# Down tiles inside the last gate and up, and the last norms of a decoder layer on ScalarE

## The chip, the cores and the metric

The kernel runs on one core of one Trainium2 chip. The metric is the time of one execution in microseconds (us). All numbers on engines come from one profiled execution of the kernel before; TensorE, VectorE, ScalarE, GpSimd and the queue of SyncE (SP) run side by side and wait for each other by semaphores.

## What is computed

A decoder layer over 8 sequences of 256 tokens, 512 wide, in fp32:

```python
q = x @ wq.T                      # 32 heads of 128; k and v: 8 heads of 128
k = x @ wk.T
v = x @ wv.T
s = q @ k.T * scale               # causal, window of 64 tokens
o = softmax(s) @ v
x1 = layernorm(x + o @ wo.T)
Wg, Wu, Wd = dequant_nf4(...)     # 4 bit codes, one absmax per block of 64; width 1792
h = silu(x1 @ Wg.T) * (x1 @ Wu.T)
out = layernorm(x1 + h @ Wd.T)
```

## The kernel before

Every engine has a program written out by hand; the order of its instructions is the order of the code, and semaphores tie the engines together. To keep fp32 accuracy each operand is split in a high and a low part (ScalarE copies the high part, VectorE or GpSimd subtracts for the low part), and each product is three matmul passes of 128x512 (`PASSES`): high with high, high with low, low with high.

The work has three stages. First the values `v` and part of the q and k products. Then 64 attention steps (`STEPS`), one for each sequence and group of heads; step n runs the scores of n and n + 1, the context of n - 1 and the output projection of n - 2, two tiles each (`project_out`, `add_y`). Up to step 56 the q and k products (`product(p)`) are placed between them; such a step is `busy(n)`. Last the FFN: 28 steps (`FFN_STEPS` = 7 groups of hidden columns x 4 blocks of 512 tokens). FFN step s multiplies gate and up for two chunks c of 128 hidden columns (24 matmuls each, `GU` banks), then the down product of step s - 1, four token tiles of 6 matmuls each (`DOWN` banks). ScalarE does silu and the high parts of `hid`, VectorE the product of gate and up, the low parts, and the adds of `DOWN` into the accumulator `acc` or `acc0`.

The FFN weights are 84 chunks of codes (`CHUNKS`). For a chunk ScalarE makes eight pair values (`pair_values`), VectorE takes bits and merges in three selects (`take_bits`, `merge`), GpSimd multiplies and splits (`scale`), and SP parks the result in memory. `MID_STEPS` lists the attention steps that expand one chunk each: before the change 35 of them, the last one step 56, which is also the last busy step. The other 49 chunks are spread over the first 22 FFN steps (`ffn_chunks`), two or three to a step, three in steps 4, 8, 13, 17 and 21.

Two layer norms: `batch_stats` or `tile_stats` (statistics of a tile of 128 tokens), `variances`, a square root on ScalarE (`std`), `invert_std` on VectorE, then `norm(t)`. Tiles 0 to 7 of the first norm are done at the end of the attention: VectorE norms tiles 0 to 3 at the end of step 63 and 4 to 7 in step 64, TensorE turns them with an identity (`turn_x1`), and `split_x1` writes their parts, which the FFN's first matmul waits for (`x1_lo`). Of the second norm four tiles are done after each of the last FFN steps: VectorE norms two and GpSimd two of tiles 0 to 3, 4 to 7 and 8 to 11, and VectorE alone tiles 12 to 15, in two pairs (`last_norm`). SP then issues the output: three DMAs of 1 MB and two of 512 KB.

What decides the order around the change, in TensorE's program at the start of a step, where `y_before` stands for the last add that read the same bank:

```python
pe.wait_ge(o_lo, 2 * n + tt + 1)
if y_before(n, tt):

    pe.wait_ge(y_added, y_before(n, tt))
```

## Time and profile before

| | us |
|---|---|
| median of three runs | 1587.78 |
| lowest and highest | 1587.73, 1588.58 |
| the profiled execution's own time | 1587.08 |
| its span, first to last instruction | 1585.2 |
| TensorE busy in the span | 1556.6 |
| VectorE busy | 1155.9 |
| ScalarE busy | 1009.6 |
| GpSimd busy | 935.0 |

TensorE is busy for 98% of the span. The attention steps after the products end at 1114.27 us of the span, the FFN follows. TensorE's last matmul ends at 1574.98, and 10.2 us of the span come after it. The profiled execution is 1.9 us longer than its span, and 0.7 us below the median of the runs.

### The profile page before, as it was taken

The numbers are of one execution on the slowest core, as the hardware profiler recorded it, in microseconds if no ns is written. First come the engines' busy times: TensorE is split into PE (matmuls) and PEld (weight loads), VectorE is DVE, ScalarE is ACT, GpSimd is POOL, SyncE is SP. The second block draws the span as 40 slices with busy tenths as digits, with TensorE's granted clock in tenths as the row PEclk, the third lists the DMA queues.
The fourth block names the chain that finished last, engine by engine and source line by source line (L and its number), as shares of the span: only waits on it lengthen the run. The fifth ranks groups of instructions, "written<-read, shape, count | busy, mean of one in ns | idle before, by whom it ended". The sixth has DMA issues, their size and how long they took to land.

```text
span 1585.2 us, 25670 instructions
## 1 busy us (share of the span) xinstructions
PE 1556.6 (98%) x7792; PEld 1315.0 (83%) x7792; DVE 1155.9 (73%) x2663; ACT 1009.6 (64%) x2952; POOL 935.0 (59%) x978
## 2 busy tenths in 40 slices
PE   8999999999999999999999999999999999999997
PEld 6887888888888888888888888888888888888886
DVE  5535877787877788877778877777878777767536
ACT  5535877777777777877777877775545554554222
POOL 2645787887776787777787778672234333333212
PEclk9999999999999999999999999999999999999999
DMA  8887555655656656775655555463244242442202
GB/s 296 287 296 256 181 171 162 179 167 160 187 156 212 190 164 177 226 220 162 183 159 174 166 180 158 150 216 95 62 148 156 64 154 67 160 148 75 100 2 106
DMA packets 167593, 260.51 MB, mean 164 GB/s; under 512 B 15520, under 2 KB 124192, under 8 KB 167328
## 3 DMA queue, kind: packets, MB, share of 16 engines
q1 hardware_dynamic: 167456, 258.86, 51.7%
q8 instruction: 64, 1.05, 0.3%
q14 instruction: 73, 0.60, 0.1%
HBM read 169.67 MB, written 89.13 MB: 163 GB/s over the span
## 4 chain that ended last, share of the span: by engine, by line
PE 94%; DVE 2%; DMA 1%; POOL 1%; ACT 1%; issue 1%; SPq 0%; DVEq 0%; POOLq 0%; ACTq 0%
PE ps L696 23%; PE ps L763 21%; PE ps L841 19%; PE ps L860 9%; PE ps L674 6%; PE ps L744 5%; PE ps L711 5%; PE ps L731 3%; PE ps L713 2%; PE ps L780 0%; DVE acc L1135 0%; DMA wv_raw<-w_v 0%; POOL q_parts L1448 0%; DVE stats L1434 0%; DMA pair_value_mid<-xT 0%
## 5 line engine op out<-in xcount | busy, mean ns | idle before, releaser
L696 PE MATMUL ps<-xc,wc 128*128 128x512 f32 x1680 | 433.9, 395 | 3.7 <-ACT s_sb L871 3.3
L763 PE MATMUL ps<-wo_parts,o_parts 128*128 128x512 f32 x1536 | 371.8, 391 | 2.9 <-issue 2.9
L696 PEld LDWEIGHTS ps<-xc,wc 128*128 128x128 f32 x1680 | 305.1, 188 | 62.9 <-issue 5.1
L763 PEld LDWEIGHTS ps<-wo_parts,o_parts 128*128 128x128 f32 x1536 | 286.8, 188 | 64.7 <-issue 4.1
L841 PE MATMUL ps<-x_parts,ffn_w 128*128 128x512 f32 x1344 | 309.6, 389 | 0.0
L841 PEld LDWEIGHTS ps<-x_parts,ffn_w 128*128 128x128 f32 x1344 | 252.2, 188 | 52.2
L986 ACT ACTIVATE probs<-probs,neg_max 128x128 f32<-128x128 f32 x512 | 198.6, 392 | 50.7 <-DVE neg_max L1220 50.1
L1135 DVE TENSOR_TENSOR acc<-ps,acc 128x512 f32<-128x512 f32 x240 | 157.7, 681 | 64.8 <-PE ps L763 62.0
L1448 POOL TENSOR_TENSOR q_parts<-qk_raw,q_parts 128x512 fp32r<-128x512 f32 x128 | 176.1, 1381 | 17.2 <-ACT q_parts L871 17.1
L1448 POOL TENSOR_TENSOR pair_value_late<-pair_value_late,absmax_sb_late 128x256 f32<-128x256 f32 x49 | 36.2, 738 | 251.7 <-DVE pair_value_late L1205 251.7
L1448 POOL TENSOR_TENSOR wo_parts<-wo_raw,wo_parts 128x512 fp32r<-128x512 f32 x60 | 87.9, 1465 | 142.8 <-ACT wo_parts L871 142.8
L1448 POOL TENSOR_TENSOR probs<-probs,row_inv 128x512 f32<-128x512 f32 x128 | 138.4, 1084 | 39.4 <-DVE row_inv L1229 39.2
L1205 DVE COPY_PREDICATED pair_value_mid<-code_bits_mid,pair_value_mid 128x1024 f32<-128x1024 uint8 (+2 forms) x105 | 135.1, 1287 | 33.0 <-ACT pair_value_mid L955 30.6
L860 PE MATMUL ps<-ffn_w,hid 128*128 128x512 f32 x672 | 156.7, 389 | 0.0
L1099 ACT ACTIVATE silu_g<-ps 128x512 f32<-128x512 f32 x56 | 33.5, 598 | 190.6 <-PE ps L841 190.6
L860 PEld LDWEIGHTS ps<-ffn_w,hid 128*128 128x128 f32 x672 | 126.2, 188 | 26.2
L1205 DVE COPY_PREDICATED pair_value_late<-code_bits_late,pair_value_late 128x1024 f32<-128x1024 uint8 x147 | 129.5, 881 | 3.5
L711 PE MATMUL ps<-k_parts,q_parts 128*128 128x256 f32 x512 | 130.3, 332 | 1.8 <-POOL q_parts L1448 0.9
L955 ACT ACTIVATE pair_value_late<-code_bits_late 128x256 f32<-128x256 uint8 x392 | 124.9, 403 | 2.5 <-DVE code_bits_late L1191 2.5
L1220 DVE CUSTOM_DVE_ANT_0 probs<-ps,probs 128x128 f32<-128x128 f32 x512 | 118.3, 287 | 4.4
L871 ACT ACTIVATE s_sb<-ps 128x512 f32<-128x512 f32 x120 | 70.8, 590 | 71.2 <-PE ps L696 71.2
L1132 DVE TENSOR_TENSOR o_parts<-ps,o_parts 128x512 fp32r<-128x512 f32 x128 | 84.3, 686 | 41.4 <-ACT o_parts L871 41.2
(86 smaller groups left out, 2720.7 us busy)
## 6 DMA issues: line engine op xcount, KB each, us to landing
qk_scr<-c_sb SPq DMA_DIRECT2D x160, 256.0 KB, 3.6
qk_raw<-qk_scr SPq DMA_DIRECT2D x64, 640.0 KB, 4.4
v_parts<-v_scr SPq DMA_DIRECT2D x192, 128.0 KB, 2.9
ffn_w<-ffn_parts SPq DMA_DIRECT2D x21, 1024.0 KB, 8.8
w_raw<-w_units SPq DMA_DIRECT2D x40, 512.0 KB, 5.1
v_scr<-v_stage SPq DMA_DIRECT2D x32, 512.0 KB, 4.0
wo_raw<-w_o SPq DMA_DIRECT2D x60, 256.0 KB, 3.7
ffn_parts<-w_split_late SPq DMA_DIRECT2D x49, 256.0 KB, 2.7
```

What stands on the lines that cost most here:

```text
L674: mm = nc.tensor.matmul(V_BANK[i % 5], xv[:, j % 3, s, k, :], wv[:, vh, m, k, :], start=(k == 0 and n == 0), stop=(k == KT - 1 and n == 2))
L696: mm = nc.tensor.matmul(to, wc[:, slot, s, k, :], xc[:, slot, m, k, :], start=(slot in (0, 1, 3) and k == 0 and n == 0), stop=(k == 1 and ...
L711: nc.tensor.matmul(score[:, j, :, :], q_parts[:, HI, c, j, :], k_parts[n % 2][:, :, ws:ws + P], start=True, stop=False)
L763: mm = nc.tensor.matmul(y_bank(n, tt), o_half(n, tt)[:, s, h, :], wo_parts[:, (HQ * gq + h) % WO_RING, m, :], start=(h == 0 and k == 0), s ...
L841: mm = nc.tensor.matmul(GU[2 * c + kind], w[:, st_, i, col:col + P], xp[tb // 2][:, mv, k, (tb % 2) * 512:(tb % 2) * 512 + 512], start=(k ...
L860: mm = nc.tensor.matmul(DOWN[tt], hid[(s - 1) % 2][:, st_, c, tt * P:(tt + 1) * P], w[:, mv, 4 + c, :], start=(c == 0 and n == 0), stop=(c ...
L955: pair = nc.scalar.activation(ck.buffer("pair")[:, k, :], ck.buffer("bits")[:, 0, :], ACT.Copy, bias=base, scale=slope)
L986: e = nc.scalar.activation(at_, at_, ACT.Exp, bias=neg_max[:, c, j:j + 1], scale=-1.0, accum_out=row_sum[:, c, j:j + 1])
L1135: return nc.vector.tensor_tensor(dst, a, b, ALU.add)
L1205: nc.vector.copy_predicated(view[:, :, 0, :], ck.buffer("bits")[:, level:level + 1, :].broadcast_to([P, 8 >> level, CW]), view[:, :, 1 << ...
L1220: m = nc.vector.tensor_tensor_reduce(out=tile, in0=score[:, j, 0, :], in1=tile, scale=-SCALE, scalar=3.4e38, op0=ALU.add, op1=ALU.min, acc ...
L1448: return nc.gpsimd.tensor_tensor(dst, a, b, op)
```

## The change

Four edits.

1. `MID_STEPS` now also asks for `busy(n + 1)`, so step 56 no longer expands a chunk. There are 34 mid chunks and 50 late ones; FFN steps with three chunks are now 3, 7, 10, 14, 18 and 21.
2. At the end of the attention VectorE does `split_probs(63)` before the norms of tiles 0 to 3 and the statistics of batch 61, and in step 64 the norms of tiles 4 to 7 before the statistics of batch 62.
3. In the last FFN step with gate and up (s = 27) the down products of tiles 8 and 9 stand between the two chunks c of gate and up; the adds, the statistics and the parts of `hid` for the first chunk move with them on VectorE and ScalarE.
4. The final norm of tiles 8, 9, 12, 13 and 15 goes to ScalarE as one `Identity` activation with scale `rstd` and a bias `shift` = -mean x rstd, which VectorE computes in a small instruction (`shifts`, in the memory of `row_inv`). VectorE keeps tile 14, GpSimd tiles 10 and 11. The reciprocal for tiles 8 to 11 now stands behind the add of tile 12. SP's waits follow.

VectorE's program around step 56, before. `pair_value_mid` is the chunk, `acc<-ps,acc` the add of `project_out(54, 1)`, `mean_var` the variances of tiles 0 to 7, `pt_parts` the low parts of the turned probabilities:

```order
L1135 TENSOR_TENSOR c_sb<-ps,s_sb 128x512
L1205 COPY_PREDICATED pair_value_mid<-code_bits_mid,pair_value_mid 128x4x256
L1205 COPY_PREDICATED pair_value_mid<-code_bits_mid,pair_value_mid 128x2x256
L1205 COPY_PREDICATED pair_value_mid<-code_bits_mid,pair_value_mid 128x256
L1135 TENSOR_TENSOR acc<-ps,acc 128x512
L1264 BN_AGGR mean_var<-stats 128x2 x8
L1132 TENSOR_TENSOR pt_parts<-ps,pt_parts 128x512 x2
L1215 TENSOR_TENSOR probs<-ps,mask_sb 128x512
```

And after:

```order
L1166 TENSOR_TENSOR c_sb<-ps,s_sb 128x512
L1166 TENSOR_TENSOR acc<-ps,acc 128x512
L1295 BN_AGGR mean_var<-stats 128x2 x8
L1163 TENSOR_TENSOR pt_parts<-ps,pt_parts 128x512 x2
L1246 TENSOR_TENSOR probs<-ps,mask_sb 128x512
```

The three selects of the chunk no longer stand ahead of the add.

VectorE's program at the end of step 63 and in step 64, before. `rstd` is the reciprocal for tiles 0 to 7, `acc<-acc,mean_var,rstd` a norm, `x_parts` the low parts of the turned tiles that the FFN reads:

```order
L1270 RECIPROCAL rstd<-rstd 128x8
L1274 TENSOR_SCALAR acc<-acc,mean_var,rstd 128x512 x4
L1257 BN_STATS stats<-acc 128x6 x2
L1132 TENSOR_TENSOR pt_parts<-ps,pt_parts 128x512 x2
L1135 TENSOR_TENSOR acc<-ps,acc 128x512
L1132 TENSOR_TENSOR o_parts<-ps,o_parts 128x2x4x64
L1132 TENSOR_TENSOR x_parts<-ps,x_parts 128x4x128 x4
L1135 TENSOR_TENSOR acc<-ps,acc 128x512
L1132 TENSOR_TENSOR o_parts<-ps,o_parts 128x2x4x64
L1257 BN_STATS stats<-acc 128x6 x2
L1274 TENSOR_SCALAR acc<-acc,mean_var,rstd 128x512 x4
L1135 TENSOR_TENSOR acc<-ps,acc 128x512
```

And after:

```order
L1301 RECIPROCAL rstd<-rstd 128x8
L1163 TENSOR_TENSOR pt_parts<-ps,pt_parts 128x512 x2
L1305 TENSOR_SCALAR acc<-acc,mean_var,rstd 128x512 x4
L1288 BN_STATS stats<-acc 128x6 x2
L1166 TENSOR_TENSOR acc<-ps,acc 128x512
L1163 TENSOR_TENSOR o_parts<-ps,o_parts 128x2x4x64
L1163 TENSOR_TENSOR x_parts<-ps,x_parts 128x4x128 x4
L1166 TENSOR_TENSOR acc<-ps,acc 128x512
L1163 TENSOR_TENSOR o_parts<-ps,o_parts 128x2x4x64
L1305 TENSOR_SCALAR acc<-acc,mean_var,rstd 128x512 x4
L1288 BN_STATS stats<-acc 128x6 x2
L1166 TENSOR_TENSOR acc<-ps,acc 128x512
```

The low parts of the probabilities stand first, and the second four norms stand ahead of the statistics.

TensorE's last rows, before, L841 being gate and up and L860 down:

```order
L860 MATMUL ps<-ffn_w,hid 128x512 x24
L841 MATMUL ps<-x_parts,ffn_w 128x512 x48
L860 MATMUL ps<-ffn_w,hid 128x512 x24
L841 MATMUL ps<-x_parts,ffn_w 128x512 x48
L860 MATMUL ps<-ffn_w,hid 128x512 x48
L154 UNCONDITIONAL_BRANCH
```

And after (L864 and L844):

```order
L864 MATMUL ps<-x_parts,ffn_w 128x512 x48
L844 MATMUL ps<-ffn_w,hid 128x512 x24
L864 MATMUL ps<-x_parts,ffn_w 128x512 x24
L844 MATMUL ps<-ffn_w,hid 128x512 x12
L864 MATMUL ps<-x_parts,ffn_w 128x512 x24
L844 MATMUL ps<-ffn_w,hid 128x512 x36
L154 UNCONDITIONAL_BRANCH
```

Twelve of the 24 down matmuls of step 27 moved ahead of the second 24 of gate and up.

VectorE's program from the last products of gate and up (`hid_f`) to the reciprocal of tiles 8 to 11 and the norms behind it, before:

```order
L1387 TENSOR_TENSOR hid_f<-ps,silu_g 128x512 x2
L1132 TENSOR_TENSOR hid<-hid_f,hid 128x512 x2
L1135 TENSOR_TENSOR acc<-ps,acc 128x512 x2
L1434 BN_STATS stats<-acc 128x6
L1135 TENSOR_TENSOR acc<-ps,acc 128x512
L1434 BN_STATS stats<-acc 128x6
L1135 TENSOR_TENSOR acc<-ps,acc 128x512
L1434 BN_STATS stats<-acc 128x6 x2
L1264 BN_AGGR mean_var<-stats 128x2 x4
L1270 RECIPROCAL rstd<-rstd 128x4
L1274 TENSOR_SCALAR acc<-acc,mean_var,rstd 128x512 x2
L1135 TENSOR_TENSOR acc<-ps,acc 128x512 x2
```

And after, `row_inv<-mean_var,rstd` being the shifts:

```order
L1420 TENSOR_TENSOR hid_f<-ps,silu_g 128x512
L1166 TENSOR_TENSOR acc<-ps,acc 128x512 x2
L1479 BN_STATS stats<-acc 128x6 x2
L1163 TENSOR_TENSOR hid<-hid_f,hid 128x512
L1420 TENSOR_TENSOR hid_f<-ps,silu_g 128x512
L1163 TENSOR_TENSOR hid<-hid_f,hid 128x512
L1166 TENSOR_TENSOR acc<-ps,acc 128x512 x2
L1479 BN_STATS stats<-acc 128x6 x2
L1295 BN_AGGR mean_var<-stats 128x2 x4
L1166 TENSOR_TENSOR acc<-ps,acc 128x512
L1301 RECIPROCAL rstd<-rstd 128x4
L1493 SCALAR_TENSOR_TENSOR row_inv<-mean_var,rstd 128x4
```

Two adds and two statistics moved ahead of the second product, and the add of tile 12 ahead of the reciprocal; two norms are gone from VectorE.

```diff
--- before.py
+++ after.py
@@ -113,7 +113,7 @@
 SWITCH_STEPS = [n_ for n_, i_ in PLACED if SLOTS * SWITCH - 1 <= PLACED[n_, i_] <= SLOTS * (SWITCH + 1)]
-MID_STEPS = [n_ for n_ in range(2, STEPS) if busy(n_) and n_ % 3 != 1 and not min(SWITCH_STEPS) <= n_ <= max(SWITCH_STEPS) + 1]
+MID_STEPS = [n_ for n_ in range(2, STEPS) if busy(n_) and busy(n_ + 1) and n_ % 3 != 1 and not min(SWITCH_STEPS) <= n_ <= max(SWITCH_STEPS) + 1]
 MID_CHUNK = {n_: f_ for f_, n_ in enumerate(MID_STEPS)}
@@ -179,6 +179,8 @@
         row_sum, row_inv = sb("row_sum", [P, 2, NB]), sb("row_inv", [P, 2, NB])
+
+        shift = row_inv[:, :, :].rearrange("p c j -> p (c j)")
         stats, mean_var, rstd = sb("stats", [P, TT, 6]), sb("mean_var", [P, TT, 2]), sb("rstd", [P, TT])
@@ -292,6 +294,7 @@
             sem("out_normed"), sem("out_normed_too"), sem("last_normed"), sem("out_stored"))
+        shift_done, act_normed = sem("shift_done"), sem("act_normed")
         eps_set = sem("eps_set")
@@ -652,10 +655,14 @@
                 if hi_ <= TT - 4:
-                    sp.wait_ge(out_normed, hi_ // 2)
+                    sp.wait_ge(out_normed, min(hi_ // 2, 4))
                     sp.wait_ge(out_normed_too, hi_ // 2)
+                    if hi_ == TT - 4:
+                        sp.wait_ge(act_normed, 2)
                 else:
-                    sp.wait_ge(last_normed, hi_ - (TT - 4))
+                    sp.wait_ge(act_normed, 4 if hi_ < TT else 5)
+                    if hi_ == TT:
+                        sp.wait_ge(last_normed, 1)
                 tiles = acc0[:, lo_:hi_, :] if hi_ <= TT // 2 else acc[:, lo_ - TT // 2:hi_ - TT // 2, :]
@@ -823,6 +830,22 @@
+            def down(s, tiles):
+
+                w = ffn_w[(s - 1) // TB % 2]
+                if s == 1:
+                    pe.wait_ge(x1_lo, TT)
+                pe.wait_ge(hid_lo, 2 * (s - 1) + 2)
+                for tt in tiles:
+                    if s > 1:
+                        pe.wait_ge(out_added, 4 * (s - 2) + tt + 1)
+                    for c in range(2):
+                        for n, (st_, mv) in enumerate(PASSES):
+                            mm = nc.tensor.matmul(DOWN[tt], hid[(s - 1) % 2][:, st_, c, tt * P:(tt + 1) * P],
+                                                  w[:, mv, 4 + c, :], start=(c == 0 and n == 0),
+                                                  stop=(c == 1 and n == 2))
+                    mm.then_inc(down_done, 1)
+
             def ffn(s):
@@ -846,21 +869,13 @@
                                     turn_x1(t)
-                if s > 0:
-                    mg, tb = divmod(s - 1, TB)
-                    w = ffn_w[mg % 2]
-                    if s == 1:
-                        pe.wait_ge(x1_lo, TT)
-                    pe.wait_ge(hid_lo, 2 * (s - 1) + 2)
-                    for tt in range(4):
-                        if s > 1:
-                            pe.wait_ge(out_added, 4 * (s - 2) + tt + 1)
-                        for c in range(2):
-                            for n, (st_, mv) in enumerate(PASSES):
-                                mm = nc.tensor.matmul(DOWN[tt], hid[(s - 1) % 2][:, st_, c, tt * P:(tt + 1) * P],
-                                                      w[:, mv, 4 + c, :], start=(c == 0 and n == 0),
-                                                      stop=(c == 1 and n == 2))
-                        mm.then_inc(down_done, 1)
+                        if s == FFN_STEPS - 1 and c == 0:
+
+                            down(s, range(2))
+                if s == FFN_STEPS - 1:
+                    down(s, range(2, 4))
+                elif s > 0:
+                    down(s, range(4))
@@ -1097,6 +1112,8 @@
                         nc.scalar.activation(silu_g[:, c, :], GU[2 * c], ACT.Silu).then_inc(silu_done, 1)
+                        if s == FFN_STEPS - 1 and c == 0:
+                            split_hid(s, 0)
                         if s == 0 and c == 0:
@@ -1108,9 +1125,8 @@
                             split_x1(t)
-                    for c in range(2):
-                        act.wait_ge(hid_ready, 2 * s + c + 1)
-                        copy(hid[s % 2][:, HI, c, :], hid_f[:, c, :]).then_inc(hid_hi, 1)
+                    for c in range(1 if s == FFN_STEPS - 1 else 0, 2):
+                        split_hid(s, c)
                     for f in chunks[1:]:
@@ -1118,10 +1134,25 @@
                     std(FINAL + tb)
+                    if tb == TB - 2:
+                        norms(FINAL + tb, range(8, 10))
                     if tb == TB - 1:
+                        norms(FINAL + tb, range(12, 14))
                         std(FINAL + 1 + tb)
+                        norms(FINAL + 1 + tb, range(15, 16))
...
             GU = bank[0:4]
+
+            def split_hid(s, c):
+                act.wait_ge(hid_ready, 2 * s + c + 1)
+                copy(hid[s % 2][:, HI, c, :], hid_f[:, c, :]).then_inc(hid_hi, 1)
+
+            def norms(n, tiles):
+                act.wait_ge(shift_done, n - FINAL - 1)
+                for t in tiles:
+                    nc.scalar.activation(acc_tile(t), acc_tile(t), ACT.Identity, bias=shift[:, t - 8:t - 7],
+                                         scale=rstd[:, t:t + 1]).then_inc(act_normed, 1)
+
             pack(MID)
@@ -1318,6 +1349,10 @@
                     split_probs(n - 1)
+                if n == STEPS:
+                    for t in range(4):
+                        norm(t).then_inc(x1_normed, 1)
+                    batch_stats(n - 3)
                 if n < STEPS:
@@ -1362,13 +1397,11 @@
                         invert_std(0)
-                        for t in range(4):
-                            norm(t).then_inc(x1_normed, 1)
-                if (n - 2) // BPT == 2 * G - 1:
-                    batch_stats(n - 2)
                 if n == STEPS:
...
                         norm(t).then_inc(x1_normed, 1)
+                if (n - 2) // BPT == 2 * G - 1 and n != STEPS - 1:
+                    batch_stats(n - 2)
                 if n == STEPS - 8:
@@ -1385,6 +1418,12 @@
                         nc.vector.tensor_tensor(hid_f[:, c, :], GU[2 * c + 1], silu_g[:, c, :], ALU.mult).then_inc(hid_ready, 1)
+                        if s == FFN_STEPS - 1 and c == 0:
+                            add_down(s, 0)
+                            add_down(s, 1)
+                            tile_stats(s, (s - 1) % TB, 0)
+                            tile_stats(s, (s - 1) % TB, 1)
+                            split_hid(s, 0)
                         if s == 0 and c == 0:
@@ -1396,9 +1435,8 @@
                             split_x1(t)
-                    for c in range(2):
-                        dve.wait_ge(hid_hi, 2 * s + c + 1)
-                        low(hid[s % 2][:, LO, c, :], hid_f[:, c, :], hid[s % 2][:, HI, c, :]).then_inc(hid_lo, 1)
+                    for c in range(1 if s == FFN_STEPS - 1 else 0, 2):
+                        split_hid(s, c)
                     for f in chunks[1:]:
@@ -1406,26 +1444,33 @@
                     final = s - 1 >= FFN_STEPS - TB
-                    for tt in range(4):
-                        dve.wait_ge(down_done, 4 * (s - 1) + tt + 1)
-                        row = acc_tile(tb * 4 + tt)
-                        add(row, DOWN[tt], row).then_inc(out_added, 1)
-                        if final and tt > 0:
+                    ahead = 2 if s == FFN_STEPS - 1 else 0
+                    for tt in range(ahead, 4):
+                        add_down(s, tt)
+                        if s == FFN_STEPS and tt == 0:
+                            invert_std(FINAL + tb - 1)
+                            shifts(FINAL + tb - 1)
+                        if final and tt > ahead:
                             tile_stats(s, tb, tt - 1)
...
                         if final and tb == TB - 1 and tt == 3:
-                            last_norm(FINAL + tb)
+                            invert_std(FINAL + tb)
+                            shifts(FINAL + tb)
                     if final:
                         tile_stats(s, tb, 3)
-                        if tb < TB - 1:
+                        if tb < TB - 2:
                             variances(FINAL + tb)
...
                                 norm(t).then_inc(out_normed, 1)
+                        elif tb == TB - 2:
+                            variances(FINAL + tb)
                         else:
                             variances(FINAL + 1 + tb)
-                            last_norm(FINAL + 1 + tb)
+                            invert_std(FINAL + 1 + tb)
+                            shifts(FINAL + 1 + tb)
+                            norm(TT - 2).then_inc(last_normed, 1)
@@ -1433,10 +1478,20 @@
-            def last_norm(n):
-                invert_std(n)
-                for t in range(*NORM_RANGES[n]):
-                    norm(t).then_inc(last_normed, 1)
+            def add_down(s, tt):
+                dve.wait_ge(down_done, 4 * (s - 1) + tt + 1)
+                row = acc_tile((s - 1) % TB * 4 + tt)
+                add(row, DOWN[tt], row).then_inc(out_added, 1)
+
+            def split_hid(s, c):
+                dve.wait_ge(hid_hi, 2 * s + c + 1)
+                low(hid[s % 2][:, LO, c, :], hid_f[:, c, :], hid[s % 2][:, HI, c, :]).then_inc(hid_lo, 1)
+
+            def shifts(n):
+
+                lo_, hi_ = NORM_RANGES[n]
+                nc.vector.scalar_tensor_tensor(shift[:, lo_ - 8:hi_ - 8], mean_var[:, lo_:hi_, 0:1].rearrange("p t a -> p (t a)"),
+                                               -1.0, rstd[:, lo_:hi_], ALU.mult, ALU.mult).then_inc(shift_done, 1)
```

## Rows read from the trace of the kernel before

**Rows 1.** The page, part 1: busy us, share of the span, instructions.
```profile
PE 1556.6 (98%) x7792; PEld 1315.0 (83%) x7792; DVE 1155.9 (73%) x2663; ACT 1009.6 (64%) x2952; POOL 935.0 (59%) x978
```

**Rows 2.** Timeline, TensorE, step 56: start, us, instruction, idle before.
```profile
1023.99 2.89 PE L763 MATMUL ps<-wo_parts,o_parts 128*128 128x512 f32 x12
...
1028.40 0.22 PE L713 MATMUL ps<-k_parts,q_parts 128*128 128x128 f32 x1
1030.16 3.00 PE L763 MATMUL ps<-wo_parts,o_parts 128*128 128x512 f32 x12 [1.54 <-issue]
```

**Rows 3.** Timeline, VectorE, the same stretch.
```profile
1025.56 3.92 DVE L1205 COPY_PREDICATED pair_value_mid<-code_bits_mid,pair_value_mid 128x1024 f32<-128x1024 uint8 x3 [0.20 <-ACT pair_value_mid L955]
1029.38 0.68 DVE L1135 TENSOR_TENSOR acc<-ps,acc 128x512 f32<-128x512 f32 x1
```

**Rows 4.** Timeline, TensorE, end of the attention and start of the FFN.
```profile
1095.84 3.00 PE L763 MATMUL ps<-wo_parts,o_parts 128*128 128x512 f32 x12
1100.44 1.66 PE L744 MATMUL ps<-pt_parts,v_parts 128*128 128x512 f32 x9 [1.60 <-issue]
...
1103.60 5.73 PE L763 MATMUL ps<-wo_parts,o_parts 128*128 128x512 f32 x24
1109.63 2.03 PE L780 MATMUL ps<-ident,acc 128*128 128x128 f32 x16 [0.30 <-DVE acc L1274]
...
1114.27 8.12 PE L841 MATMUL ps<-x_parts,ffn_w 128*128 128x512 f32 x35
```

**Rows 5.** Timeline, VectorE, the same stretch.
```profile
1096.64 1.92 DVE L1274 TENSOR_SCALAR acc<-acc,mean_var,rstd 128x512 f32<-128x512 f32 x4
1098.47 1.28 DVE L1257 BATCH_NORM_STATS2 stats<-acc 128x6 f32<-128x512 f32 x2
1099.67 1.27 DVE L1132 TENSOR_TENSOR pt_parts<-ps,pt_parts 128x512 fp32r<-128x512 f32 x2
...
1106.65 0.69 DVE L1135 TENSOR_TENSOR acc<-ps,acc 128x512 f32<-128x512 f32 x1 [0.96 <-PE ps L763]
...
1111.46 2.48 DVE L1132 TENSOR_TENSOR x_parts<-ps,x_parts 128x512 fp32r<-128x512 f32 x4
```

**Rows 6.** Timeline, TensorE, the last 40 us.
```profile
1553.06 11.04 PE L841 MATMUL ps<-x_parts,ffn_w 128*128 128x512 f32 x48
1563.94 11.04 PE L860 MATMUL ps<-ffn_w,hid 128*128 128x512 f32 x48
```

**Rows 7.** Timeline, VectorE, the last 25 us.
```profile
1565.38 1.48 DVE L1132 TENSOR_TENSOR hid<-hid_f,hid 128x512 fp32r<-128x512 f32 x2
...
1572.41 0.18 DVE L1270 RECIPROCAL rstd<-rstd 128x4 f32<-128x4 f32 x1 [0.36 <-ACT rstd L1009]
...
1580.99 1.00 DVE L1274 TENSOR_SCALAR acc<-acc,mean_var,rstd 128x512 f32<-128x512 f32 x2
```

**Rows 8.** GpSimd's norms of tiles 10 and 11: ns min/median/max, first and last start.
```profile
L1584 POOL TENSOR_SCALAR acc<-acc,mean_var,rstd x2: 2068/2208/2347, 1572.7 to 1575.0; 128x512 f32<-128x512 f32 x2
```

**Rows 9.** SP's queue, the first and the last of the last three output DMAs.
```profile
1577.16 0.37 SPq L660 DMA_DIRECT2D out<-acc  x1
...
1582.02 0.37 SPq L660 DMA_DIRECT2D out<-acc  x1
```

**Rows 10.** The line that issues the output: us from issue to landing.
```profile
DMA to landing us min/median/max: 2.8/4.2/4.2
```

**Rows 11.** Stretches: us, busy PE, PEld, DVE, ACT, POOL, PEclk, DMA share, GB/s.
```profile
1259.30:1275.60 16.30, 16.30 (x73) 13.52 (x72) 14.90 (x20) 10.11 (x30) 8.43 (x9) 1.00 0.30 97
...
1580.00:1581.00 1.00, 0.00 (x0) 0.00 (x0) 0.57 (x5) 0.29 (x1) 0.00 (x0) 0.50 1.05 383
```

**Rows 12.** The page, part 5, costliest groups: exponentials; merges of late chunks.
```profile
L986 ACT ACTIVATE probs<-probs,neg_max 128x128 f32<-128x128 f32 x512 | 198.6, 392 | 50.7 <-DVE neg_max L1220 50.1
...
L1205 DVE COPY_PREDICATED pair_value_late<-code_bits_late,pair_value_late 128x1024 f32<-128x1024 uint8 x147 | 129.5, 881 | 3.5
```

**Rows 13.** Groups on ScalarE by shape, the last 39 us: copies of 512 columns.
```profile
L871 ACT ACTIVATE hid<-hid_f 128x512 fp32r<-128x512 f32 x4 | 2.5, 629 | 0.5 <-DVE hid_f L1387 0.5
```

## The prediction

> **What bounds the kernel now.** I read the page's busy times first: TensorE is busy for 1556.6 of 1585.2 us [rows 1], so only its waits, its start and what follows its last matmul can be worth anything. A waits view by engine and stretch then gives three waits after step 56 of the attention, and none in the whole FFN. The timelines of two engines at these places name the cause. Ends of matmuls are printed 0.16 beyond the next one's start (1553.06 + 11.04 = 1564.10 against 1563.94 [rows 6]); a real wait is the idle time plus 0.16.
>
> First wait [rows 2, 3]: `project_out(55, 0)` starts at 1030.16 after 1.54 idle. It needs the bank that `add_y(54, 1)` reads, and VectorE does that add only at 1029.38, behind the three merges of step 56's chunk (3.92 us from 1025.56). Second and third [rows 4, 5]: `context(63)` starts at 1100.44 after 1.60 idle, as the low parts of the probabilities (1099.67) stand behind four norms and two statistics; the transposes of tiles 4 to 7 start at 1109.63 after 0.30 idle, behind two statistics and the first norm.
>
> Last the tail [rows 6 to 11]: TensorE ends at 1574.98 and VectorE's last norm at 1581.99. But three output DMAs follow closely: 1 MB issued at 1577.16, when GpSimd has normed tiles 10 and 11, then two of half a MB, the last at 1582.02. In between the 16 DMA engines are at 1.05 of their time and 383 GB/s, that is, full.
>
> **The chunk out of step 56.** With the merges gone, `add_y(54, 1)` waits only for its product: started at 1023.99, plus 3.05 (as from 1103.60 to the add at 1106.65 [rows 4, 5]) is 1027.04. From such an add to TensorE's start is 0.78 (1029.38 to 1030.16), so 1027.8, ahead of the 1028.46 at which TensorE is free. The wait goes whole: 1.54 + 0.16 = **1.7 us**. Next late would be the low parts of `probs(56)`: VectorE has them by about 1029.4, and `context(56)` asks at 1031.3. The park of chunk 33 moves one step earlier on SP's queue, ahead of a load of values that waits for a context of the same step anyway; chunk codes and absmax loads of that step go.
>
> The chunk comes back in the FFN as a fiftieth chunk in 22 steps, six steps with three chunks instead of five. A stretch of 16.3 us with the work of a three-chunk step holds 14.90 us of VectorE, 10.11 of ScalarE and 8.43 of GpSimd under a TensorE that is busy throughout [rows 11]. I cost it at 0; uncovered, one chunk is 3 x 0.88 = 2.6 us of VectorE's merges [rows 12].
>
> **Low parts ahead of norms.** `context(63)` can start 1.60 + 0.16 = 1.76 sooner, at 1098.68, if the first low part is there: VectorE ends its reciprocal at about 1096.6 and the first low part at 1097.3. The four norms then run from 1097.9 to 1099.7, and the first transpose asks at about 1100.2. `project_out(62, 1)` starts at 1103.60 - 1.76 = 1101.84, its add at 1104.89. VectorE comes to that add at about 1104.5, so the chain goes on from TensorE, not from VectorE's queue. Tiles 4 to 7's norms now precede the two statistics of batch 62, so their transposes no longer wait 0.30 + 0.16 = 0.46: TensorE would be ready for the FFN 1.76 + 0.46 = 2.22 earlier, at 1112.05. But the FFN also needs the low parts of x1, and there VectorE runs without a gap: from the add at 1106.65 to the end of 1111.46 + 2.48 = 1113.94 are 7.29 us of the same work in another order. From 1104.89 that ends at 1112.18, and the FFN starts at about 1112.25 instead of 1114.27: **2.0 us**. The bounds are 1.76 (nothing of the third wait) and 2.22.
>
> **The tail.** Twelve down matmuls go ahead of the second gate and up, so that product is ready 12/48 x 10.88 = 2.72 later [rows 6]. That costs the second low part of `hid` 2.72: 1566.78 becomes 1569.50, and the down products of the last four tiles, which TensorE could start at 1569.38, start some 0.2 late. In return VectorE has two adds and two statistics behind it. What remains before the reciprocal for tiles 8 to 11 is two adds and two statistics (2.4), the aggregates (0.4) and, newly, the add of tile 12 (0.6): 1572.9 instead of 1572.41 [rows 7], **0.5 later**. GpSimd, which norms tiles 10 and 11, starts with it. Its first norm took 2.347, beside two VectorE norms, the second 2.068, beside adds and statistics: 4.4 in all [rows 8]; VectorE's two norms go to ScalarE, so I take 2 x 2.07 = 4.14. GpSimd ends 0.5 - 0.27 = 0.23 later, at 1577.3, and the 1 MB DMA goes out at 1577.4.
>
> The Trainium skill bears on this ("SBUF — State Buffer", § Who interferes with whom): VectorE and GpSimd share a port pair under an exclusive lock, and a VectorE `tensor_scalar` may take it. The two durations agree. Without that rule GpSimd would keep its 4.4, and the sum would be 0.3 smaller.
>
> From there VectorE has no norms but the one of tile 14. Adds and statistics at 0.6 each bring the scale and shift of tiles 12 and 13 at about 1577.4. ScalarE's norm is an operation that the trace doesn't show: between a 512 column copy, 0.63, and four times a 128 column exponential with a bias from memory, 4 x 0.39 = 1.57 [rows 12, 13]; nearest is the copy, same columns. Two such norms, then square root, reciprocal, shift and one more norm give the last tile at about 1579.9, **2.1 sooner** than 1581.99. With 0.63 nothing of it counts but a part, since the DMAs are full: 1 MB landed 4.2 after issue, half a MB 2.8 [rows 10], so each half MB in a row costs 1.4. From 1577.4: 1581.6, 1583.0, 1584.4. Before, the last landed at 1582.02 + 2.8 = 1584.82. That is **0.4 us**. It holds while the last DMA is issued by about 1581.6; three norms stand in a row, so the norm may cost (1581.6 - 1579.9)/3 more, up to 1.2 us. At 1.57 the last norm ends at 1582.9 and the tail is 0.9 longer than before. A norm can't gain below 0.63, as it reads and writes as much as the copy.
>
> The Trainium skill ("ScalarE: Activation LUTs", § What ACT_TABLE_LOAD costs) has a fixed part, 0.833 ns per column and some 93 ns for each per-partition operand, as an estimate 0.80 us here; by it the tail's 0.4 stands. Its § Rules for kernel authors would keep multiply and add on VectorE, which speaks against the move; no row times such a norm yet.
>
> **The sum.** 1.7 + 2.0 + 0.4 = 4.1 us. The profiled execution took 1587.08 (span 1585.2) and would take 1583.0; it lay 0.7 under the median of the runs, 1587.78, which is what the forecast starts from: **1583.7**, by its own terms 1583.0 to 1584.4.
>
> **Rivals.** (a) The tail is bound by the last norm, not by the DMAs: its 2.1 count in full, 5.8 in all, **1582.0**. The issue to landing times and the 383 GB/s speak against it: 10 in 100. (b) Low parts first doesn't help, as VectorE is the bound there: its norms, now behind the low parts, hold up the transposes, and the 2.0 go: **1585.7**. Against it: VectorE sat idle 0.96 right before the add at 1106.65, and its first norm has 1.7 to the first transpose. For it: after the change hardly any idle time is left there. 16. (c) ScalarE's norm costs 1.57: 1.7 + 2.0 - 0.9 = 2.8, **1585.0**; 7. (d) Slower: the sixth three-chunk step, and shorter distances between them (three steps instead of four), let VectorE fall behind. In such a stretch 16.3 - 14.9 = 1.4 us are left. If merges there cost what step 56's did, 3.92 instead of 2.6 for a chunk, three chunks add 3.9, TensorE waits 2.5 in each of six steps, 15 in all: **1598.7**. It decides once the adds of a step end after TensorE's next down matmuls ask for their banks. Five such steps ran without a wait: 4.
>
> **Chances.** The forecast has 63. A measurement of this kernel can tell about 0.2%, 3.2 us, from no change: faster is below 1584.6. That is nearly all of the forecast and (a): 70. Within: a rest of the forecast, (b) and (c): 26. Slower: 4. The range from 1582.5 to 1585.7 leaves out (a) and (d), 14.
>
> **What would show it.** TensorE without idle time before `project_out(55, 0)`, before `context(63)` and before the transposes; the FFN's first matmul at about 1110.6 (3.7 earlier), its last then within 0.3 of where that puts it; no waits between. In the tail the reciprocal for tiles 8 to 11 about 0.5 later against TensorE's own time, GpSimd's norms 2.07 each, ScalarE's 0.6 to 0.8, the last norm well ahead, and DMAs without a gap. A gap between the last two DMAs, or GpSimd's norms slower beside ScalarE's, would make the tail term wrong; any new wait of TensorE before the FFN the second.

## The result and the profile after

| | before | after |
|---|---|---|
| median of 20 runs each, us | 1587.86 | 1583.64 |
| lowest and highest | 1585.93, 1589.22 | 1581.41, 1585.85 |
| span of the profiled execution | 1585.20 | 1581.19 |

The ratio after to before is 0.9974, with a 95% interval from 0.9968 to 0.9980: 4.2 us less, give or take 1.0. The forecast was 1583.7.

Both programs can be cut at the same four places, each a start of TensorE's: the product before `project_out(55, 0)`, `project_out(55, 0)` itself, the FFN's first matmul, and the last gate and up. The table is the differences between the starts in the rows; it is used for every run below, as it leaves out what happens before step 56. The end of the span is taken from the trace to 0.01 us, where the page prints 0.1.

| us between | before | after | difference |
|---|---|---|---|
| the two products around step 56 | 6.17 | 4.49 | -1.68 |
| then to the FFN | 84.11 | 82.07 | -2.04 |
| FFN up to its last gate and up | 438.79 | 438.88 | +0.09 |
| then to the end of the span | 32.14 | 31.61 | -0.53 |

TensorE's waits after 900 us, where the kernel before had three ([rows 2, 4]), by what released them (total, times, longest):

```profile
PE ps L864 <- DVE x_parts L1163: 0.3, 1, 0.3
```

Timeline of TensorE, step 56 (answers to [rows 2]). The second product follows the scores without idle time:

```profile
1024.14 2.89 PE L770 MATMUL ps<-wo_parts,o_parts 128*128 128x512 f32 x12
...
1028.57 0.22 PE L720 MATMUL ps<-k_parts,q_parts 128*128 128x128 f32 x1
1028.63 2.98 PE L770 MATMUL ps<-wo_parts,o_parts 128*128 128x512 f32 x12
1031.45 0.84 PE L751 MATMUL ps<-pt_parts,v_parts 128*128 128x512 f32 x3
```

VectorE in the same stretch ([rows 3]). Where three merges stood ahead of the add, it is now VectorE that waits, 1.56 for the product:

```profile
1027.08 0.69 DVE L1166 TENSOR_TENSOR acc<-ps,acc 128x512 f32<-128x512 f32 x1 [1.56 <-PE ps L770]
...
1028.23 1.26 DVE L1163 TENSOR_TENSOR pt_parts<-ps,pt_parts 128x512 fp32r<-128x512 f32 x2
```

TensorE at the end of the attention ([rows 4]). Neither `context(63)` (line 751) nor the second set of transposes (line 787) has an idle time; 0.25 is left ahead of the FFN:

```profile
1094.33 3.00 PE L770 MATMUL ps<-wo_parts,o_parts 128*128 128x512 f32 x12
1097.16 1.56 PE L751 MATMUL ps<-pt_parts,v_parts 128*128 128x512 f32 x9
...
1105.79 1.91 PE L787 MATMUL ps<-ident,acc 128*128 128x128 f32 x16
1107.46 2.99 PE L770 MATMUL ps<-wo_parts,o_parts 128*128 128x512 f32 x12
1110.70 8.45 PE L864 MATMUL ps<-x_parts,ffn_w 128*128 128x512 f32 x36 [0.25 <-DVE x_parts L1163]
```

VectorE there ([rows 5]). The low parts of the probabilities come first; from the add at 1103.27 it runs without a gap to the low parts of x1, which end at 1110.56:

```profile
1095.26 1.29 DVE L1163 TENSOR_TENSOR pt_parts<-ps,pt_parts 128x512 fp32r<-128x512 f32 x2 [0.21 <-ACT pt_parts L886]
1096.46 1.91 DVE L1305 TENSOR_SCALAR acc<-acc,mean_var,rstd 128x512 f32<-128x512 f32 x4
...
1103.27 0.69 DVE L1166 TENSOR_TENSOR acc<-ps,acc 128x512 f32<-128x512 f32 x1
...
1106.30 1.28 DVE L1288 BATCH_NORM_STATS2 stats<-acc 128x6 f32<-128x512 f32 x2
...
1108.09 2.47 DVE L1163 TENSOR_TENSOR x_parts<-ps,x_parts 128x512 fp32r<-128x512 f32 x4
```

The end, TensorE ([rows 6]), VectorE ([rows 7]), ScalarE's norms and GpSimd's, all from the timeline. The reciprocal comes 19.81 after the start of the last gate and up; before it was 1572.41 - 1553.06 = 19.35:

```profile
1549.58 5.60 PE L864 MATMUL ps<-x_parts,ffn_w 128*128 128x512 f32 x24
...
1563.18 8.70 PE L844 MATMUL ps<-ffn_w,hid 128*128 128x512 f32 x36
...
1569.39 0.17 DVE L1301 RECIPROCAL rstd<-rstd 128x4 f32<-128x4 f32 x1
...
1569.66 4.14 POOL L1639 TENSOR_SCALAR acc<-acc,mean_var,rstd 128x512 f32<-128x512 f32 x2 [12.36 <-DVE rstd L1301]
...
1569.79 1.52 ACT L1153 ACTIVATE acc<-acc,row_inv,rstd 128x512 f32<-128x512 f32 x2 [0.56 <-DVE row_inv L1493]
...
1576.03 0.81 ACT L1153 ACTIVATE acc<-acc,row_inv,rstd 128x512 f32<-128x512 f32 x1 [0.43 <-DVE row_inv L1493]
```

The line that issues the output, its last two DMAs: us from issue to landing ([rows 10]). The last one is issued at 1576.9 and takes 3.9:

```profile
DMA to landing us min/median/max: 3.9/4.0/4.1
```

Stretches of the last microseconds ([rows 11] for the columns). From 1576 to 1580 the DMA engines are at 1.03 and 1.01 of their time, at 380 GB/s and more, with no gap:

```profile
1574.00:1576.00 2.00, 0.00 (x0) 0.00 (x0) 1.05 (x6) 1.60 (x3) 0.00 (x0) 0.81 0.61 236
1576.00:1578.00 2.00, 0.00 (x0) 0.00 (x0) 0.46 (x1) 0.81 (x1) 0.00 (x0) 0.50 1.03 380
1578.00:1580.00 2.00, 0.00 (x0) 0.00 (x0) 0.00 (x0) 0.00 (x0) 0.00 (x0) 0.50 1.01 383
```

### The profile page after: what moved, and what is told of

Its sections match the earlier page's. It is cut to its first block, busy times and chain, and to the rows that moved or that the text cites. A ratio compares the mean times of both kernels' runs of the same rounds, so it can differ in the third digit from the quotient of the medians.

```text
span 1581.2 us, 25675 instructions
## 1 busy us (share of the span) xinstructions
PE 1556.1 (98%) x7792; PEld 1314.5 (83%) x7792; DVE 1155.8 (73%) x2661; ACT 1013.4 (64%) x2957; POOL 936.3 (59%) x978
## 4 chain that ended last, share of the span: by engine, by line
PE 94%; DVE 2%; DMA 2%; ACT 1%; POOL 1%; issue 1%; SPq 0%; POOLq 0%; ACTq 0%; DVEq 0%
PE ps L703 23%; PE ps L770 21%; PE ps L864 19%; PE ps L844 9%; PE ps L681 6%; PE ps L751 5%; PE ps L718 5%; PE ps L738 3%; PE ps L720 2%; DMA qk_raw<-qk_scr 1%; DMA wv_raw<-w_v 0%; DVE acc L1166 0%; DMA pair_value_mid<-xT 0%; PE ps L787 0%; POOL q_parts L1503 0%
## 5 line engine op out<-in xcount | busy, mean ns | idle before, releaser
L864 PE MATMUL ps<-x_parts,ffn_w 128*128 128x512 f32 x1344 | 309.9, 389 | 0.3 <-DVE x_parts L1163 0.3
L864 PEld LDWEIGHTS ps<-x_parts,ffn_w 128*128 128x128 f32 x1344 | 252.0, 188 | 52.9 <-issue 0.6
L844 PE MATMUL ps<-ffn_w,hid 128*128 128x512 f32 x672 | 157.2, 389 | 0.1
L1236 DVE COPY_PREDICATED pair_value_mid<-code_bits_mid,pair_value_mid 128x1024 f32<-128x1024 uint8 (+2 forms) x102 | 131.5, 1289 | 32.7 <-ACT pair_value_mid L970 30.3
L844 PEld LDWEIGHTS ps<-ffn_w,hid 128*128 128x128 f32 x672 | 126.0, 188 | 26.7 <-DVE hid L1163 0.5
```

What stands on the lines that cost most here:

```text
L844: mm = nc.tensor.matmul(DOWN[tt], hid[(s - 1) % 2][:, st_, c, tt * P:(tt + 1) * P], w[:, mv, 4 + c, :], start=(c == 0 and n == 0), stop=(c ...
L864: mm = nc.tensor.matmul(GU[2 * c + kind], w[:, st_, i, col:col + P], xp[tb // 2][:, mv, k, (tb % 2) * 512:(tb % 2) * 512 + 512], start=(k ...
L1236: nc.vector.copy_predicated(view[:, :, 0, :], ck.buffer("bits")[:, level:level + 1, :].broadcast_to([P, 8 >> level, CW]), view[:, :, 1 << ...
```

## The experiments

Single executions of a kernel scatter by 1 to 2 us to either side, so each kernel is read in two ways: the ratio to the kernel before, run beside it on the same chip, and the four stretches of its one profile. The stretches repeat to some 0.05 from kernel to kernel where nothing was changed; a ratio alone can't tell a part of half a microsecond from nothing.

| kernel | median (before beside it) | ratio, 95% interval | step 56 | to the FFN | FFN | end |
|---|---|---|---|---|---|---|
| before | | | 6.17 | 84.11 | 438.79 | 32.14 |
| after | 1583.64 (1587.86) | 0.9974 [0.9968, 0.9980] | 4.49 | 82.07 | 438.88 | 31.61 |
| chunk only | 1586.29 (1587.79) | 0.9989 [0.9980, 0.9998] | 4.47 | 84.06 | 438.76 | 32.15 |
| low parts only | 1586.53 (1587.79) | 0.9990 [0.9981, 0.9999] | 6.18 | 82.08 | 438.89 | 32.15 |
| tail only | 1586.62 (1587.79) | 0.9996 [0.9987, 1.0006] | 6.19 | 84.06 | 438.79 | 31.62 |
| down tiles not moved | 1582.83 (1587.79) | 0.9970 [0.9958, 0.9981] | 4.47 | 82.05 | 438.90 | 31.29 |
| 1 MB DMA in two | 1582.20 (1587.19) | 0.9971 [0.9962, 0.9980] | 4.48 | 82.06 | 438.88 | 30.50 |
| ScalarE slower | 1583.18 (1587.19) | 0.9977 [0.9967, 0.9987] | 4.47 | 82.05 | 438.86 | 31.83 |
| 28 chunks early | 1587.62 (1587.19) | 1.0004 [0.9995, 1.0013] | 4.48 | 82.08 | 444.23 | 31.62 |
| three edits | 1581.13 (1587.19) | 0.9962 [0.9949, 0.9974] | 4.47 | 81.62 | 438.77 | 30.17 |
| 31 chunks early | 1583.40 (1587.22) | 0.9977 [0.9967, 0.9986] | 4.48 | 82.04 | 439.09 | 31.62 |
| last DMA by tile | 1581.31 (1587.22) | 0.9964 [0.9952, 0.9977] | 4.49 | 81.63 | 438.77 | 30.04 |
| tile 13 on VectorE | 1580.86 (1587.22) | 0.9958 [0.9946, 0.9971] | 4.48 | 81.64 | 438.77 | 29.84 |
| 28 chunks, one swapped | 1587.30 (1586.65) | 1.0009 [0.9999, 1.0018] | 4.47 | 82.05 | 444.57 | 31.62 |

### The three parts alone

The chunk out of step 56, in the kernel before:

```diff
-MID_STEPS = [n_ for n_ in range(2, STEPS) if busy(n_) and n_ % 3 != 1 ...
+MID_STEPS = [n_ for n_ in range(2, STEPS) if busy(n_) and busy(n_ + 1) and n_ % 3 != 1 ...
```

> The kernel before with one edit: step 56 expands no chunk. Nothing is left out. The theory (the wait of project_out(55, 0) was all that the chunk cost, and the FFN hides the fiftieth chunk) says 1.7 us less than before, all of it between steps 54 and 57, and an FFN of 438.8 us as before. The rival (the chunk only moves its price, 2.6 us of merges, into the FFN) says 0.9 us more than before, with a wait in one of the FFN steps with three chunks.

Measured: step 56's stretch is 1.70 shorter, the others are within 0.05 of before. So the theory holds, and the chunk costs nothing in the FFN. The span of this profile is 1585.2, as before's, because 1.77 were lost earlier, in a part that the edit doesn't touch: the first product of the table starts at 1025.76, not at 1023.99. That loss is told under what was not expected.

The low parts ahead of the norms, in the kernel before:

```diff
+                if n == STEPS:
+                    for t in range(4):
+                        norm(t).then_inc(x1_normed, 1)
+                    batch_stats(n - 3)
...
                         invert_std(0)
-                        for t in range(4):
-                            norm(t).then_inc(x1_normed, 1)
-                if (n - 2) // BPT == 2 * G - 1:
-                    batch_stats(n - 2)
                 if n == STEPS:
                     for t in range(4, 8):
                         norm(t).then_inc(x1_normed, 1)
+                if (n - 2) // BPT == 2 * G - 1 and n != STEPS - 1:
+                    batch_stats(n - 2)
```

> The kernel before with one edit: in step 64 VectorE writes the low parts of the probabilities ahead of the norms of tiles 0 to 7 and the last statistics. Nothing is left out. The theory (VectorE's 7.29 us from the add of project_out(62, 1) to the last low part of x1 set the FFN's start) says 2.0 us less than before, with a wait of some 0.3 us left before the FFN. The rival (VectorE is the bound throughout, its order doesn't matter) says 0; the rival that the two waits simply vanish says 2.22 and no wait left.

Measured: 2.03 less up to the FFN, and this wait left, TensorE's only one after step 56:

```profile
1114.05 4.13 PE L841 MATMUL ps<-x_parts,ffn_w 128*128 128x512 f32 x17 [0.27 <-DVE x_parts L1132]
```

So VectorE's chain sets the FFN's start, not the sum of the two waits. The FFN's own stretch is 0.10 longer: its first 36 matmuls take 8.45, where they took 8.35.

The changes of the tail alone: the kernel after the change with the two edits above undone.

> The kernel before with the changes of the last two FFN steps and of the tail, without the moved chunk and without the moved low parts. Nothing is left out. The theory (the output DMAs are full from the 1 MB one on, which starts when GpSimd has normed tiles 10 and 11) says 0.4 to 0.6 us less than before, although the last norm ends 1.7 us sooner. The rival (the last norm sets the end) says 1.7 us less.

Measured: 0.52 less from the last gate and up to the end, while the last norm ends 1.7 sooner. The parts add up: 1.70, 2.03 less the 0.10, and 0.52 make 4.15; the four stretches of the whole change make 4.16, its medians 4.22. Of this kernel the ratio alone shows nothing, as its interval holds 1.

### What the down tiles are worth

The kernel after the change, with `down` of the last step but one in one piece again:

```diff
-                        if s == FFN_STEPS - 1 and c == 0:
-
-                            down(s, range(2))
-                if s == FFN_STEPS - 1:
-                    down(s, range(2, 4))
-                elif s > 0:
-                    down(s, range(4))
+                if s > 0:
+                    down(s, range(4))
```

> The kernel after the change with one part undone: the down tiles of the last but one step are not moved ahead of the last gate and up; the five norms stay on ScalarE. Nothing is left out. The theory (the end goes by GpSimd's norms and the DMAs behind them; the move makes the second low part of the hidden values 2.72 us later and clears two adds and two statistics from VectorE) says that the two nearly cancel: between 0.3 us less and 0.3 us more than the changed kernel, with the reciprocal for tiles 8 to 11 within 0.5 us. The rival (the move is what makes the tail shorter) says at least 0.6 us more than the changed kernel.

Measured: the end is 0.33 shorter than after the change, just outside what was expected. The reciprocal for tiles 8 to 11 comes 19.47 after the start of the last gate and up instead of 19.81, and GpSimd's norms and the DMAs behind it move with it. In both kernels VectorE runs without a gap from the last low part of `hid` to this reciprocal. With the tiles moved that low part ends 2.72 later, and two adds and two statistics fewer stand behind it, which are worth 2.4. The down product has a stall inside too, as the weight loads in the timeline of after show; but VectorE waits for none of its results, so the stall is not what makes the reciprocal late:

```profile
1566.15 5.31 PEld L844 LDWEIGHTS ps<-ffn_w,hid 128*128 128x128 f32 x24 [0.51 <-DVE hid L1163]
```

So edit 4, the norms on ScalarE, carries the tail's gain: 0.86 without the moved down tiles, 0.53 with them.

### What bounds the end

The output DMA of tiles 8 to 11 as two:

```diff
+        OUT_RANGES = [(0, 4), (4, 8), (8, 10), (10, 12), (12, 14), (14, 16)]
...
+                elif hi_ == 10:
+                    sp.wait_ge(act_normed, 2)
+                elif hi_ == 12:
+                    sp.wait_ge(out_normed_too, 6)
```

> The kernel after the change with the 1 MB output DMA of tiles 8 to 11 issued as two of half a MB: tiles 8 and 9 when ScalarE has normed them (about 1571.5), tiles 10 and 11 when GpSimd has (1573.8). Nothing is left out. The theory (the last two DMAs queue behind the 1 MB one; the last landed 3.9 after its issue) says that the last now lands 2.8 after its issue, as one with nothing ahead of it did in the kernel before, so the end comes 1.0 to 1.1 us sooner against the start of the last gate and up. The rival (3.9 is the latency of such a DMA, and the last norm sets the end) says 0.

Measured: 1.11 less at the end. The last norm is where it was (27.26 after the last gate and up), but each of the last four DMAs now lands 2.8 after its issue:

```profile
L670 SPq DMA_DIRECT2D out<-acc x4: 372/372/373, 1569.9 to 1575.4; - x4
...
DMA to landing us min/median/max: 2.8/2.8/2.8
```

So in the changed kernel the queued transfers set the end. The Trainium skill ("SBUF — State Buffer", § Summary: rules for kernel authors) wants one DMA and not several where the transfer is the bound; here two were 1.11 faster, since the first was issued 2.5 before the second's data was there (1569.87 and 1572.36).

ScalarE slower ahead of the last norm:

```diff
                         std(FINAL + 1 + tb)
+                        copy(silu_g[:, :, :], hid_f[:, :, :])
+                        copy(hid[0][:, HI, :, :], hid_f[:, :, :])
                         norms(FINAL + 1 + tb, range(15, 16))
```

> The kernel after the change with two more copies of 1024 columns on ScalarE ahead of the norm of tile 15, some 2.1 us of work; they write buffers that nobody reads any more. It stands for a slow ScalarE norm. The theory (the DMAs give the last norm 1.1 us of room, the 3.9 from issue to landing against 2.8) says 1.0 us more than the changed kernel. The rival (the last norm sets the end) says 2.1 more; the rival that it is nowhere near the end says 0.

Measured: 0.22 more. ScalarE's timeline of this kernel, from the last square root on:

```profile
1574.31 0.28 ACT L1024 ACTIVATE rstd<-mean_var,eps_sb 128x2 f32<-128x2 f32 x1
1574.49 1.04 ACT L886 ACTIVATE silu_g<-hid_f 128x1024 f32<-128x1024 f32 x1
1575.44 1.04 ACT L886 ACTIVATE hid<-hid_f 128x1024 fp32r<-128x1024 f32 x1
1576.39 0.80 ACT L1155 ACTIVATE acc<-acc,row_inv,rstd 128x512 f32<-128x512 f32 x1
```

From the start of the square root to that of the norm it is 2.08 here, where it was 0.71 after the change, 0.43 of it idle. The last norm ends at 1577.19, 28.62 after the last gate and up instead of 27.26: 1.36 later, not 2.1. The end moved by 0.22, so 1.14 of room was there, against the 1.1 of the theory. What the expectation had wrong was how far the copies push the norm, not the room.

### Where a fiftieth chunk would cost

Of the chunks, 28 stay in the attention, where the changed kernel has 34 and the kernel before 35. That is six more in the FFN than after the change; the expectation counts seven, from before:

```diff
-... <= max(SWITCH_STEPS) + 1]
+... <= max(SWITCH_STEPS) + 1][:28]
```

> The kernel after the change with seven more chunks taken out of the attention steps: the last steps of the list expand none, and 56 chunks stand in the first 22 FFN steps, 12 of them with three chunks. Nothing is left out. The theory (a three-chunk step is hidden with 1.4 us to spare on VectorE) says an FFN of 438.8 us as before, no wait in it, and no change of the whole time but what the attention gains, which has no wait left to lose: within 0.5 us of the changed kernel. The rival (d) of the prediction (three-chunk steps in close order make VectorE late) says a wait of up to 2.5 us in each three-chunk step, up to 30 us.

Measured: the FFN takes 5.35 longer than after the change, and the theory falls; but of the 12 three-chunk steps two brought a wait, not each as rival (d) has it. TensorE waits 0.69 in step 4 and 2.40 in step 11, which with the 0.16 of each are 3.4. Behind the second wait the clock was granted at 0.79 on average over 8 us, and the 24 down matmuls there take 7.31, where the others take 5.60: 1.71 more. Some 0.2 is left. The timeline of this kernel shows SP's queue, ScalarE, VectorE and TensorE; the last line is the stretch after the wait (busy TensorE, PEclk, DMA share, GB/s):

```profile
1280.54 1.90 SPq L554 DMA_DIRECT2D ffn_w<-ffn_parts  x3
...
1282.48 1.60 SPq L427 DMA_DIRECT2D code_sb_late<-codes  x1
...
1293.62 0.42 ACT L886 ACTIVATE code_u_late<-code_sb_late 128x256 uint8<-128x256 uint8 x1 [4.44 <-DMA code_sb_late<-codes]
...
1294.08 0.43 DVE L1222 TENSOR_TENSOR code_bits_late<-code_u_late,bit_of 128x256 int32<-128x256 int32 x1 [6.07 <-ACT code_u_late L886]
...
1302.28 4.11 PE L844 MATMUL ps<-ffn_w,hid 128*128 128x512 f32 x10 [2.40 <-DVE acc L1166]
...
1302.00:1310.00 8.00, 7.72 (x27) 0.79 0.45 130
```

The codes issued at 1282.48 stand right behind 3 MB of the next group's weights. From issue to landing they took 11.1, where 3.0 is the median of this line in the FFN. ScalarE has the codes only at 1293.6, and VectorE sits idle for 6.07 until their copy is there. The first wait stands behind such a late load too: ScalarE waited 4.67 for codes up to 1163.97, and step 3 has three chunks. Late codes alone cost nothing. ScalarE waited 4.70 and 5.17 for them in the FFN of the kernel before, and 4.48 once more in this one, and TensorE didn't wait.

With 31 chunks in the attention, three fewer than after the change (the expectation's four are again from before), nine steps have three, none adjacent:

> The kernel after the change with four more chunks taken out of the attention steps (31 there, 53 in the FFN, nine three-chunk steps). The run with 28 had its two waits in the FFN, 3.1 us, near the steps where three-chunk steps follow each other closely: the longer one, 2.4, behind the only two that stand next to each other. Here none are adjacent, five pairs are two steps apart. Nothing is left out. The theory (a three-chunk step leaves VectorE 1.4 us and a two-chunk step some more, so only adjacent ones run out of it) says no wait over 0.3 us in the FFN and 438.8 us for it. The rival (two steps apart is already too close) says waits of 0.7 us or more.

Measured: 439.09, no wait of TensorE behind its first matmul. The 0.21 over after the change is in steps 19 to 21, of which 19 and 21 have three chunks, behind late codes once more (5.53 up to 1424.77). With 28 again, and the third chunk of step 10 in step 8:

```diff
+    first, end = first + (s in (9, 10)), end + (s in (8, 9))
```

> The kernel with 28 chunks in the attention steps, with one chunk moved: the third chunk of FFN step 10 goes to step 8, so steps 7, 8 and 9 have three chunks each and step 10, in which SP loads 3 MB of the next group's weights, has two. Nothing is left out. The theory (what made TensorE wait 2.4 us in step 11 was a load of codes of the chunks, 4.4 us late behind the 3 MB, together with a three-chunk step next to it; VectorE alone keeps up) says the wait of 2.4 and the low clock behind it go, and the FFN takes 439.5 to 440.5 us instead of 444.2. The rival (adjacent three-chunk steps make VectorE late by themselves) says waits of over 1 us in steps 8 to 10, and 444 us or more.

Measured: the wait of 2.40 and the low clock behind it are gone, as the theory had it, but the FFN takes 444.57. TensorE waits six times, 3.8 in all, in steps 4 (0.78), 7 (0.17) and 8 to 11, each time for the adds of the step before (TensorE's timeline, steps 8 to 11):

```profile
1251.71 5.72 PE L845 MATMUL ps<-ffn_w,hid 128*128 128x512 f32 x24 [0.75 <-DVE acc L1167]
1269.02 5.69 PE L845 MATMUL ps<-ffn_w,hid 128*128 128x512 f32 x24 [0.71 <-DVE acc L1167]
1286.36 5.69 PE L845 MATMUL ps<-ffn_w,hid 128*128 128x512 f32 x24 [0.77 <-DVE acc L1167]
1303.52 5.72 PE L845 MATMUL ps<-ffn_w,hid 128*128 128x512 f32 x24 [0.60 <-DVE acc L1167]
```

The starts are 17.31, 17.34 and 17.16 apart instead of 16.3. VectorE is busy for 15.16 of the first 17.31, and idle where it waits for ScalarE's copy of the codes; ScalarE in turn waits for GpSimd's split of a chunk (their timelines):

```profile
1260.82 0.42 DVE L1223 TENSOR_TENSOR code_bits_late<-code_u_late,bit_of 128x256 int32<-128x256 int32 x1 [1.52 <-ACT code_u_late L887]
...
1267.30 2.56 ACT L971 ACTIVATE pair_value_late<-code_bits_late 128x256 f32<-128x256 uint8 x8 [2.67 <-POOL w_split_late L1504]
```

So the rival was right in the total and nearly in the place, though no wait reached its 1 us, and my theory, by which the rest of the FFN would be free, fell. The six waits are of two kinds. Those of steps 4, 7 and 11 come shortly after ScalarE waited for late codes (4.89, 6.31 and 4.24). Between the last two of these ScalarE waits for no DMA, and there steps 7, 8 and 9, with three chunks one after another, make TensorE wait in steps 8, 9 and 10 by themselves. The idle times above say that such a step is filled by the chain of a chunk through ScalarE, VectorE and GpSimd, not by VectorE's busy time alone; no run takes a link of the chain out. With three-chunk steps three or four apart, as after the change, or two apart, as mostly with 31 chunks, the two-chunk steps between them make them good, and the fiftieth chunk costs nothing.

### A version that beats both

> The kernel after the change with three edits: the two down tiles are not moved, the 1 MB output DMA is split in two halves, and the statistics of step 62 come behind the low parts of x1 of tiles 4 to 7. Nothing is left out. The theory says 0.36 us for the first (as its run gave against its own last gate and up), 1.0 for the second and the 0.25 of wait before the FFN for the third: 1.6 us less than the changed kernel, 1582.0. The rival for the third (VectorE has the work to do anyway, and the wait only moves to the next norms or the first product of gate and up) says 1.35.

The third of the edits:

```diff
+                if n == STEPS + 1:
+                    batch_stats(n - 3)
-                if (n - 2) // BPT == 2 * G - 1 and n != STEPS - 1:
+                if (n - 2) // BPT == 2 * G - 1 and n not in (STEPS - 1, STEPS):
```

Measured: 1.44 less at the end (0.33 and 1.11 add up), and 0.45 less up to the FFN, with no wait ahead of it any more: the wait of 0.25, the 0.16 by which ends are printed late, and a rest. In the FFN another 0.11 went, as its first 36 matmuls take 8.32 instead of 8.45. That is 2.0 in all where 1.6 was expected: the third edit was worth 0.56, not 0.25.

The last output DMA by tiles (SP's waits follow):

```diff
-        OUT_RANGES = [(0, 4), (4, 8), (8, 10), (10, 12), (12, 14), (14, 16)]
+        OUT_RANGES = [(0, 4), (4, 8), (8, 10), (10, 12), (12, 14), (14, 15), (15, 16)]
```

> The kernel of the three edits (down tiles not moved, output of tiles 8 to 11 in two DMAs, statistics of step 62 later) with the last output DMA of half a MB issued as two of 256 KB, tile 14 when VectorE has normed it, tile 15 when ScalarE has. Nothing is left out. The theory (from issue to landing a DMA takes 1.4 us per half MB and some 1.4 on top, and nothing is ahead of the last one) says 0.7 us less from the last gate and up to the end: 29.4 instead of 30.1. The rival (the time from issue to landing does not depend on the size, or the DMA of tiles 12 and 13 is still in the way) says 0.

Measured: 30.04 instead of 30.17, 0.13 and not 0.7. A DMA of 256 KB took 2.4 at the least:

```profile
L671 SPq DMA_DIRECT2D out<-acc x2: 345/400/456, 1574.8 to 1575.2; - x2
...
DMA to landing us min/median/max: 2.4/2.5/2.7
```

From 2.8 to 2.4 for half the size: the 1.4 for half a MB that DMAs in a row showed do not come off a single one.

And the norm of tile 13 on VectorE (SP's waits follow again):

```diff
-                        norms(FINAL + tb, range(12, 14))
+                        norms(FINAL + tb, range(12, 13))
...
                             variances(FINAL + 1 + tb)
+                            norm(TT - 3).then_inc(last_normed, 1)
```

> As the kernel with the last DMA by tiles, and the norm of tile 13 goes from ScalarE to VectorE, which sits idle for 0.89 us while ScalarE ends its two norms and makes the last square root. Nothing is left out. The theory (ScalarE's norm of tile 13 holds up the last square root by about 0.6 us, and VectorE's 0.54 for it fills the gap) says 0.3 us less again, 29.1 from the last gate and up to the end. The rival (the output DMAs bind once more, as tiles 12 and 13 now go out within 1.4 us of the last) says 0 to 0.1.

Measured: 29.84, 0.20 less, though the last norm ends 0.52 sooner (26.40 after the last gate and up instead of 26.92). That is between the two: the rival's cause is there, as the last DMA, issued at 1574.4, now takes 3.0 behind those ahead of it, but it does not take the whole gain. This kernel is at 1580.86, ratio 0.9958; by its stretches it is 2.3 below the changed one.

## Why the prediction came out as it did

**The chunk, 1.7.** 1.68 measured, 1.70 alone. The step after it was sized right too: the product followed at once, and the low parts of `probs(56)` were there by 1029.5, when TensorE asked at 1031.45.

**The chunk in the FFN, 0.** Nothing alone (438.76 against 438.79). The 0.09 of the whole change came with the low parts, which show it when changed alone too (438.89). The reason given was weaker than the number: a three-chunk step does not have 1.4 to spare. Run one after another, such steps take 17.3 each. What holds is that they stand three steps or more apart.

**Low parts, 2.0.** 2.04, and 2.03 alone. VectorE's 7.29 from the add to the last low part were 7.29 (1103.27 to 1110.56), and the FFN came 3.72 sooner, counted from the first product, where 3.7 was said. The part of the third wait that comes back ahead of the FFN is the 0.25 that is left; with the statistics out of the way that went as well. The 0.10 inside the FFN's first matmuls the sum did not have.

**The tail, 0.4.** 0.53. The reciprocal came 0.46 later (0.5), GpSimd's two norms took 4.14 (4.14), the last DMAs followed without a gap, 6.9 from the first issue to the last landing (7.0). One term was mis-sized: ScalarE's norm took 0.81 (0.76 each in a pair) and not the 0.63 of the copy, so the last norm was 1.67 sooner, not 2.1. It cost nothing, as 1.1 of room lay behind it. The bound of 1.57 was added up with 0.2 too much: three norms at 0.94 more each end at 1582.7, not at 1582.9. No run has such a norm. The rule of the Trainium skill that was weighed there ("ScalarE: Activation LUTs", § What ACT_TABLE_LOAD costs) gives 0.80 as an estimate, and the trace agrees. Its advice to keep multiply and add on VectorE (§ Rules for kernel authors) is half borne out. VectorE's norm is quicker (0.54), and tile 13 back on VectorE, where it sat idle, gained 0.20. But with all its norms on VectorE the tail was 0.86 longer than with five on ScalarE.

On GpSimd the trace of the changed kernel holds both cases, the norms of tiles 6 and 7 with VectorE's norms beside the first, and those of 10 and 11 without (ns min/median/max):

```profile
L1639 POOL TENSOR_SCALAR acc<-acc,mean_var,rstd x2: 2072/2209/2346, 1552.9 to 1555.2; 128x512 f32<-128x512 f32 x2
...
L1639 POOL TENSOR_SCALAR acc<-acc,mean_var,rstd x2: 2078/2079/2080, 1569.7 to 1571.7; 128x512 f32<-128x512 f32 x2
```

2.35 beside them, 2.07 to 2.08 without: as the Trainium skill's rule on the shared port pair said ("SBUF — State Buffer", § Who interferes with whom). The 0.27 that the prediction took for this is there.

**The parts that the sum did not see.** The forecast took the tail as one. The move of the down tiles takes 0.33 of it back, since 0.34 of the 0.46 by which the reciprocal is late are theirs. The working had them in one term and didn't ask what the norms alone would bring, so it did not see that one of its four edits is a loss.

**The match of the total.** The terms were right to 0.13, and their errors partly cancel. That the median came within 0.1 of the forecast is also luck, as the interval of the ratio is 1.0 to either side.

**The rivals.** (a) The last norm does not bind: 0.53, not 1.67. (b) VectorE did hold up the FFN by 0.25, not by 2. (c) The norm costs 0.81, not 1.57. (d) Did not happen, but its mechanism exists: 5.4 to 5.7 us with 12 three-chunk steps of which some are adjacent. Its price for merges shows there once in a step, 3.53 for a chunk beside 2.58 and 2.59 for the other two of the same 17.31.

## What to carry to other kernels

Size a removed wait from the engine that is late next: here two waits of 2.22 were worth 2.04, because VectorE's own chain ended there. At the end of a kernel look first at issue and landing of the output DMAs: splitting one, so that its first half leaves when it is ready, was worth 1.11, twice the 0.53 of the changed tail. When several edits go into one term, take each back alone: the moved down tiles, in this change for the tail's sake, cost it 0.33. And the busy time of an engine in a stretch is no measure of what room a step has, if its work goes back and forth between three engines; put two such steps side by side to see it.

## What was not expected

The executions scatter by 1 to 2 us, and a part of that comes from one place. In each of the fourteen profiles TensorE waits around 510 to 523 us, where the products of the second half begin, between 1.5 and 3.4 us in all. The profile of the kernel with only the chunk moved shows what can follow. Stretches of 2 us, columns as in [rows 11], the granted clock third from the end:

```profile
516.00:518.00 2.00, 0.77 (x4) 0.31 (x2) 2.00 (x3) 2.00 (x9) 2.00 (x3) 1.00 0.00 0
518.00:520.00 2.00, 1.10 (x3) 0.94 (x4) 1.97 (x10) 2.00 (x5) 1.96 (x3) 0.68 0.66 223
520.00:522.00 2.00, 2.00 (x6) 1.55 (x5) 2.00 (x6) 1.77 (x10) 1.62 (x1) 0.50 1.01 257
522.00:524.00 2.00, 2.00 (x16) 1.88 (x15) 0.88 (x3) 2.00 (x4) 1.02 (x2) 0.96 0.92 320
```

After an idle time of 2.13 the clock was at 0.50, the 1.2 GHz level, up to about 522, and six matmuls took 2.90 there (about 1.62 in the profile of before):

```profile
518.90 2.90 PE L696 MATMUL ps<-xc,wc 128*128 128x512 f32 x6 [2.13 <-ACT s_sb L871]
```

After the 2.04 and less of the other thirteen at this place no lower clock shows. It happened once more, after the 2.40 of the kernel with 28 chunks. So a wait of TensorE can cost more than itself: the six matmuls took 1.28 longer here.
